# Making the skip gate of a chunk one stage earlier and keeping it in memory, in a pipelined Mamba block with a router

**Profiler page.** The page is one execution under the profiler, slowest core; times in us unless marked ns, Lnnn a source line. Parts: engine busy times, 40 slices in busy tenths (PEclk is TensorE's granted clock), DMA queues, the critical chain, the costliest instruction groups (busy, mean ns, idle before and its releaser), DMA issues.

```text
span 2177.1 us, 35466 instructions
## 1 busy us (share of the span) xinstructions
PE 1893.4 (87%) x12005; PEld 1585.3 (73%) x12005; DVE 1726.6 (79%) x2529; ACT 1716.2 (79%) x3404; POOL 1859.3 (85%) x1256
## 2 busy tenths in 40 slices
PE   5677777999999998999999898999989898989883
PEld 4566767878787786878778786978778686767551
DVE  3487878898898989888888988888898978888332
ACT  3489797979888897979889897988889798888221
POOL 1299999899999999999999999999989899999312
PEclk9999898999999999999999999999999999999995
DMA  5656566765766575765756585765757464645310
GB/s 174 209 189 212 184 212 206 241 215 190 242 201 223 170 265 175 245 220 184 253 177 228 186 269 177 226 227 183 250 162 250 149 229 166 218 151 184 116 49 20
DMA packets 234672, 425.92 MB, mean 196 GB/s; under 512 B 18623, under 2 KB 134907, under 8 KB 234491
## 3 DMA queue, kind: packets, MB, share of 16 engines
q1 hardware_dynamic: 234490, 423.65, 59.0%
HBM read 339.18 MB, written 84.41 MB: 195 GB/s over the span
## 4 chain that ended last, share of the span: by engine, by line
PE 31%; POOL 16%; DVE 15%; ACT 10%; issue 7%; DMA 7%; DVEq 0%; SPq 0%; POOLq 0%; ACTq 0%
DVE h L971 10%; POOL hc L613 9%; PE mixed L1363 6%; PE bank L1152 6%; PE y_sum L1157 6%; PE pair_bank L1283 4%; DMA c_all<-bc_dram 4%; ACT u_t L747 3%; PE routed L1337 3%; POOL operand L597 2%; DVE hv L1034 2%; ACT operand L728 2%; DMA dx_q<-dx_dram 2%; PE routed L1237 1%; DMA dx_dram<-dx 1%
## 5 line engine op out<-in xcount | busy, mean ns | idle before, releaser
L613 POOL TENSOR_TENSOR hc<-h,c_all 128x1024 f32<-128x1024 f32 x512 | 1205.0, 2367 | 83.0 <-DVE h L971 76.0
L971 DVE TENSOR_TENSOR_SCAN h<-operand,carry,bank 128x512 f32<-128x512 f32 x528 | 649.2, 1266 | 126.1 <-PE bank L1152 112.7
L747 ACT ACTIVATE u_t<-dx_t,lbc 128x256 f32<-128x256 f32 x1408 | 631.8, 498 | 19.0 <-PE bank L1152 18.9
L1157 PE MATMUL y_sum<-ident,hc 128*128 128x128 f32 x4096 | 601.6, 278 | 7.5 <-POOL hc L613 6.8
L1152 PE MATMUL bank<-ident,u_t 128*128 128x128 f32 x2816 | 448.6, 284 | 165.5 <-DVE h L971 162.6
L1152 PEld LDWEIGHTS bank<-ident,u_t 128*128 128x128 f32 x2816 | 336.3, 145 | 274.1 <-issue 176.3
L1157 PEld LDWEIGHTS y_sum<-ident,hc 128*128 128x128 f32 x4096 | 490.7, 144 | 47.1 <-issue 27.5
L728 ACT ACTIVATE operand<-delta_q,neg_a 128x512 f32<-128x512 f32 x704 | 480.0, 711 | 0.0
L597 POOL TENSOR_TENSOR operand<-dx_q,b_all 128x1024 f32<-128x1024 f32 x160 | 378.4, 2365 | 8.4 <-DMA b_all<-bc_dram 8.4
L728 ACT ACTIVATE bank<-delta_q,neg_a 128x512 f32<-128x512 f32 x320 | 218.1, 682 | 204.1 <-DVE h L971 203.7
L971 DVE TENSOR_TENSOR_SCAN h<-bank,carry,operand 128x512 f32<-128x512 f32 x240 | 295.8, 1268 | 27.4 <-POOL operand L597 17.0
(11 more groups left out here) (119 smaller groups left out, 1858.5 us busy)
## 6 DMA issues: line engine op xcount, KB each, us to landing
c_all<-bc_dram SPq DMA_DIRECT2D x256, 512.0 KB, 4.3
b_all<-bc_dram SPq DMA_DIRECT2D x160, 256.0 KB, 5.5
win<-in_L_attn_W_in SPq DMA_DIRECT2D x64, 512.0 KB, 6.0
wskip<-in_L_attn_W_skip SPq DMA_DIRECT2D x64, 512.0 KB, 6.5
x_dram<-x SPq DMA_DIRECT2D x64, 256.0 KB, 6.2
delta_dram<-delta SPq DMA_DIRECT2D x32, 512.0 KB, 7.6
dx_dram<-dx SPq DMA_DIRECT2D x32, 512.0 KB, 5.3
delta_q<-delta_dram SPq DMA_DIRECT2D x32, 512.0 KB, 5.9
```

The source lines that it names most:

```text
L613: nc.gpsimd.tensor_tensor(hc[:, number % 3], h[:, number % 3], c_all[:, j % 2, s % 2:s % 2 + 1].to_broadcast([P, 2, SPAN]), ALU.mult).then ...
L747: last = nc.scalar.activation(u_t[:, j % 2, b], dx_t[:, k, b], ACT.Copy, scale=lbc[:, stage % 2, b, DELTA + n:DELTA + n + 1])
L971: nc.vector.tensor_tensor_scan(h[:, number % 3, q], first, second, start, ALU.mult, ALU.add).then_inc(scan_done.sem, 1)
L1157: return matmul(to, lhsT=of, rhs=ident[:], is_transpose=True, start=start, stop=stop, skip_group_check=True)
```

**Starting point.**

| | before |
|---|---|
| median of 3 runs | 2184.91 us (2182.64 to 2185.52) |
| the profiled execution: its own time, and its span | 2178.91 us, 2177.1 us |
| busy: PE, DVE, ACT, POOL | 87%, 79%, 79%, 85% |
| DMA: moved in all, share of 16 engines | 425.92 MB, 59% |

**Reference program.**

```python
x = layernorm(resid); rn = x * rsqrt(mean(x*x) + EPS) * norm_w
skip = rn @ W_skip                                   # 512 -> 1024
xc = silu(conv4(rn @ W_in) + conv_b)                 # 512 -> 1024, causal, depthwise
delta = softplus(xc @ W_delta_1 @ W_delta_2 + b_delta_2)
Bm, Cm = xc @ W_B, xc @ W_C                          # 16 states each
h_l = h_(l-1) * exp(delta_l * A) + (delta_l * xc_l) * B_l ;  y_l = sum_n h_l * C_l
y_skip = (y + xc * W_D) * silu(skip)                 # the gate is silu(skip)
x1 = resid + layernorm(x + y_skip @ W_out)
scores = softmax(layernorm(x1) @ router_weight.T + router_bias); top 8 of 64
out = x1 + layernorm(layernorm(x1) * sum(top8) + top8 @ expert_bias)
```

**Patch.** The projection by W_skip, the tanh and the gate move from `mix` of chunk i-2 to `prep` of chunk i+2, in the same slots of a step. The gate (1 MB a chunk) is stored to `gate_dram` in four pieces behind slots 17, 20, 23 and 26 and is loaded in two halves into `ys` at slots 9 and 10 of the step whose `mix` uses it, four steps later; there `ys` is multiplied in place. `rnt` gets two buffers and is no longer stored and loaded (0.5 MB each way a chunk). The loads of W_skip follow `prep`. Of the core of the diff:

```diff
@@ -94,7 +94,7 @@
...
 
-    ahead = {"norm": i + 3, "prep": i + 2, "scan": i, "gate": i - 1, "mix": i - 2, "route": i - 3}
+    ahead = {"norm": i + 3, "prep": i + 2, "scan": i, "mix": i - 2, "route": i - 3}
     return tuple(job for job, chunk in ahead.items() if 0 <= chunk < CHUNKS)
...
@@ -126,7 +126,7 @@
...
     x_dram = nc.dram_tensor("x_dram", [2, P, ET, SPAN], F32).ap()
-    rnt_dram = nc.dram_tensor("rnt_dram", [NORMED, P, KD, T], F32).ap()
+    gate_dram = nc.dram_tensor("gate_dram", [GATES, P, ET, T], F32).ap()
     y_dram = nc.dram_tensor("y_dram", [2, 2, PAIRS, P, TB, QE], F32).ap()
...
@@ -151,7 +151,7 @@
...
         xn = sb("xn", P, TB, D)
-        rnt, rnt_gate = sb("rnt", P, KD, T), sb("rnt_gate", P, KD, T)
+        rnt = sb("rnt", P, 2, KD, T)
         kept = sb("kept", P, KEPT, 4, TB)
...
@@ -216,12 +216,10 @@
...
 
-        gate_rnt_loaded = loads_of("gate_rnt_loaded", "gate", 1)
         x_loaded = loads_of("x_loaded", "norm", 1)
...
         rn_turned, rnt_ready = signal("rn_turned", "norm", 2), signal("rnt_ready", "norm", 2)
-        rnt_stored = loads_of("rnt_stored", "norm", 1)
         win_loaded = [loads_of(f"win_loaded{k}", "prep", 2) for k in range(2)]
...
@@ -236,10 +234,12 @@
...
         x_stored = [loads_of(f"x_stored{k}", "prep", 2) for k in range(2)]
-        wskip_loaded = [loads_of(f"wskip_loaded{k}", "mix", 2) for k in range(2)]
+        wskip_loaded = [loads_of(f"wskip_loaded{k}", "prep", 2) for k in range(2)]
         acc_loaded = [loads_of(f"acc_loaded{k}", "mix", 2) for k in range(2)]
-        skip_done, thg_ready = signal("skip_done", "mix", PAIRS), signal("thg_ready", "mix", PAIRS)
-        gate_ready = signal("gate_ready", "mix", PAIRS)
+        skip_done, thg_ready = signal("skip_done", "prep", PAIRS), signal("thg_ready", "prep", PAIRS)
+        gate_ready = signal("gate_ready", "prep", PAIRS)
+        gate_stored = [loads_of(f"gate_stored{k}", "prep", 2) for k in range(2)]
+        gate_loaded = [loads_of(f"gate_loaded{k}", "mix", 1) for k in range(2)]
         y_turned, ys_ready = signal("y_turned", "mix", PAIRS), signal("ys_ready", "mix", PAIRS)
...
@@ -501,17 +501,29 @@
...
                                 sp.dma_start(xn[:], rows(i + 3)).then_inc(x_loaded.sem, 16)
-                            if "gate" in jobs_now and s == 25:
-                                if v := due(sp, rnt_stored, t - 4, 1):
-                                    sp.wait_ge(rnt_stored.sem, v)
-                                if v := due(sp, skip_done, t, PAIRS):
-                                    sp.wait_ge(skip_done.sem, v)
-                                sp.dma_start(rnt_gate[:], rnt_dram[(i - 1) % NORMED]).then_inc(gate_rnt_loaded.sem, 16)
+                            if "mix" in jobs_now and s in (9, 10):
+                                eh = s - 9
+                                of = slice(eh * HALF, (eh + 1) * HALF)
+                                for stored in gate_stored:
+                                    if v := due(sp, stored, t - 4, eh + 1):
+                                        sp.wait_ge(stored.sem, v)
+                                if v := due(sp, out_done, t - 1, TB):
+                                    sp.wait_ge(out_done.sem, v)
+                                sp.dma_start(ys[:, of], gate_dram[(i - 2) % GATES, :, of]).then_inc(
+                                    gate_loaded[eh].sem, 16)
                             if "mix" in jobs_now and s == 20:
...
                             if "prep" in jobs_now:
+                                for p in range(PAIRS):
+                                    if s == 3 * p + 17:
+                                        if v := due(sp, gate_ready, t, p + 1):
+                                            sp.wait_ge(gate_ready.sem, v)
+                                        if v := due(sp, gate_loaded[p // 2], t + 4 - GATES, 1):
+                                            sp.wait_ge(gate_loaded[p // 2].sem, v)
+                                        sp.dma_start(gate_dram[(i + 2) % GATES, :, 2 * p:2 * p + 2], thg[:, p % 2]).then_inc(
+                                            gate_stored[p % 2].sem, 16)
                                 for p in range(PAIRS):
...
@@ -545,12 +557,6 @@
...
                                                             dx_stored[eh].sem, 16)
-                            if "norm" in jobs_now and s == 18:
-                                if v := due(sp, rnt_ready, t, 2):
-                                    sp.wait_ge(rnt_ready.sem, v)
-                                if v := due(sp, gate_rnt_loaded, t - NORMED + 4, 1):
-                                    sp.wait_ge(gate_rnt_loaded.sem, v)
-                                sp.dma_start(rnt_dram[(i + 3) % NORMED], rnt[:]).then_inc(rnt_stored.sem, 16)
                             if "route" in jobs_now and s == 47:
...
@@ -795,12 +801,12 @@
...
                                         act.wait_ge(rn_turned.sem, v)
-                                    if v := due(act, in_done, t, ET):
+                                    if v := due(act, in_done, t - 1, ET):
                                         act.wait_ge(in_done.sem, v)
-                                    if v := due(act, rnt_stored, t - 1, 1):
-                                        act.wait_ge(rnt_stored.sem, v)
+                                    if v := due(act, skip_done, t - 1, PAIRS):
+                                        act.wait_ge(skip_done.sem, v)
                                     for j in range(2):
-                                        last = nc.scalar.activation(rnt[:, k + j, :],
+                                        last = nc.scalar.activation(rnt[:, (i + 3) % 2, k + j, :],
                                                                     mixed[:, j * T:(j + 1) * T],
...
@@ -838,6 +844,17 @@
...
                                         last.then_inc(delta_ready.sem, 1)
+                                for p in range(PAIRS):
+                                    if s == 3 * p + 16:
+                                        if v := due(act, skip_done, t, p + 1):
+                                            act.wait_ge(skip_done.sem, v)
+                                        if v := due(act, gate_stored[p % 2], t, p // 2):
+                                            act.wait_ge(gate_stored[p % 2].sem, v)
+                                        if v := due(act, logits_done, t - 1, 1):
+                                            act.wait_ge(logits_done.sem, v)
+                                        nc.scalar.activation(thg[:, p % 2].rearrange("p e t -> p (e t)"),
+                                                             routed[:], ACT.Tanh,
+                                                             scale=0.5).then_inc(thg_ready.sem, 1)
                                 if s == 17:
...
@@ -858,17 +875,6 @@
...
                             if "mix" in jobs_now:
-                                for p in range(PAIRS):
-                                    if s == 3 * p + 16:
-                                        if v := due(act, skip_done, t, p + 1):
-                                            act.wait_ge(skip_done.sem, v)
-                                        if v := due(act, ys_ready, t, p - 1):
-                                            act.wait_ge(ys_ready.sem, v)
-                                        if v := due(act, logits_done, t - 1, 1):
-                                            act.wait_ge(logits_done.sem, v)
-                                        nc.scalar.activation(thg[:, p % 2].rearrange("p e t -> p (e t)"),
-                                                             routed[:], ACT.Tanh,
-                                                             scale=0.5).then_inc(thg_ready.sem, 1)
                                 if s == 27:
...
@@ -900,8 +906,8 @@
...
                                         act.wait_ge(logits_done.sem, v)
-                                    if v := due(act, ys_ready, t, PAIRS):
-                                        act.wait_ge(ys_ready.sem, v)
+                                    if v := due(act, gate_stored[b], t, 2):
+                                        act.wait_ge(gate_stored[b].sem, v)
                                     nc.scalar.activation(h2t[:, b].rearrange("p k t -> p (k t)"), routed[:],
...
@@ -1049,28 +1055,25 @@
...
                                         last.then_inc(conv_done.sem, 1)
-                            if "mix" in jobs_now:
                                 for p in range(PAIRS):
...
                                             dve.wait_ge(thg_ready.sem, v)
-                                        if v := due(dve, ys_ready, t, p - 1):
-                                            dve.wait_ge(ys_ready.sem, v)
                                         nc.vector.scalar_tensor_tensor(
...
                                             op1=ALU.mult).then_inc(gate_ready.sem, 1)
```

(25 more changed lines are left out.)

**Outcome.** The kernel now needs 0.72% more time.

The changed kernel takes 2199.86 us (median of 7 runs, 2193.2 to 2204.62), the kernel before 2184.91 us on the same chip. The ratio is 1.0072 with a 95% interval of 1.0058 to 1.0087: slower by 15 us. The profiled execution of the changed kernel took 2200.28 us, at its median; that of the kernel before, 2178.91 us, lies 6 us under its median.

The account below looks back on a forecast made before the run. The prediction took the scanning steps to be bound by POOL, whose product waits mostly for the scan on DVE. Its terms, -10 + 16 + 3 + 2, were summed to 11 us slower; it forecast 2194 us, range 2179 to 2208.

Parts of the forecast that it names:

- the way to the other side: PE's idle time in the filling hides most moved projections (6 us lost, not 16), emptying gives 8 us a step: about 2178 us.
- Filling: Before the first scan, four projections (14.8 us) join PE's queue in the preparation chain: 8 us for each of two chunks, 16 lost.
- hidden behind waits is perhaps half: In the filling, perhaps half of the added work hides behind waits, leaving 8 us lost for each of two chunks.
- Table loads: In the filling, tanh between two softplus pairs adds two more ACT table loads of 1.28 us.
- Steps 0 and 1: These steps get projections beside a scan: about 3 us lost.
- Traffic: A net 1 MB more a chunk, over transfers taking 59% of the engines' time, costs about 2 us through loads of C.
- Emptying: In steps 16 and 17, without gate work, the output projection starts earlier: about 5 us back in each, 10 us in all.
- the last pair would wait for its load of y: In emptying, without gate work, this load's some 4 us transfer sets the wait; the output projection starts near 2057.

**Why the prediction was right in its total and where it was wrong.**

**Main cause.** The changed kernel is slower because the first scan starts at 138.4 us instead of 113.2. While the pipeline fills, nothing scans until two chunks are prepared, and the change puts four projections by W_skip a chunk (14.8 us of TensorE) into TensorE's program order, between the matmuls for B, C and delta. The stretch from a chunk's last x to its last dx grows from 11.5 to 21.4 us and from 12.3 to 22.7 us: 20.3 of the 25.2 us. With the gates of these two chunks left out, the first scan starts at 113.6 us and the kernel takes 2177.6 us, 22 under the changed kernel and 0.3% under the kernel before (0.9969, 0.9955 to 0.9984). With their gate work moved behind delta, both stretches are 12.3 and 12.1 us again, and the first scan starts at 129.7 us. TensorE's time is not the whole of it: with the projection cut to a quarter, some 22 of the 29.6 us of matmuls less ahead of the first scan, only 12.6 of the 25.2 us come back, since then a turn of ScalarE through the tanh stands in the chain. The Trainium skill, page "PSUM — Partial Sum Buffer", section "Engine vs sequencer instructions", says that matmuls start and complete in program order; the trace agrees, as the group for delta that is ready to go stands behind a projection of 3.62 us.

**The total.** Predicted were 2194 us, between 2179 and 2208, and slower as the likeliest; measured were 2199.86. The direction and the reason hold. Of the four terms, though, each was off, and that the total came near is partly luck, as they made up for one another: -10, +16, +3 and +2 were forecast, and -5.5, +25.2, +8.8 and -7.6 stand in the traces, with +0.5 elsewhere: 21.4 us between the traces, 15 between the medians. The forecast's sum does not meet its figures either: 11 us on 2184.91 are 2196 and not 2194, and the way to the other side adds up to -5 us, or 2180, and not 2178.

**Filling, predicted +16, measured +25.2.** The mechanism was right and the size was not. The step that failed is "hidden behind waits is perhaps half". Of the 14.8 us a chunk, some 4.6 hid in the two stretches from x to dx (14.8 less 9.9 and less 10.4), a third. Two smaller parts had no term: a load of W_in for chunk 1 lands 6.9 us after issue instead of 4.2 (TensorE idle 3.50 us ahead of it), and the stretch with the loads ahead of the first scan is 1.8 us longer. That they come from the gate's traffic is supported by a kernel that stores every gate twice: there the load lands after 8.7 us, the wait for W_in is 5.97 us and the first scan starts at 143.6 us. The loads of W_skip and the stores were not told apart.

**Table loads, named as a cost, cost nothing in the filling.** The change adds four loads of 1.28 us there. With a copy in place of the tanh they are gone and the first scan starts at 139.4 us, no earlier. They hide behind the projection; only with the projection cut to a quarter (first scan at 125.8 us) does ScalarE's turn from softplus to tanh and back stand in the chain. The Trainium skill, page "ScalarE: Activation LUTs", section "What ACT_TABLE_LOAD costs", adds a drain of about 1380 ns to a load of 1283 ns, 2.66 us for a switch. The trace has the load at 1.28 us and the next function starting 1.30 us after the load starts (62.55 and 63.85 us); here the measurement decides.

**Steps 0 and 1, predicted +3, measured +8.8** in the two traces. The size is uncertain. In two other kernels whose steps 0 and 1 hold the same work as in the changed kernel (the gates of chunks 0 and 1 left out, and the tanh replaced by a copy) the two steps took 229.4 and 224.1 us, against 221.3 in the kernel before and 223.4 in that kernel with one load moved. The means are 227.9 and 222.3 us, so the loss was more likely some 5.5 us, an estimate from these five traces; the lowest of the one kind and the highest of the other are only 0.8 us apart. That the projections beside a scan are the cause is not shown: with the projection cut to a quarter the two steps took 225.0 us, which lies within the spread of the whole one.

**Traffic, predicted +2, measured -7.6 in steps 2 to 13,** where both the added and the removed transfers run. Here the sign was wrong. The forecast priced the megabytes and did not ask where the removed transfer stood. The old kernel issued a load of 512 KB in slot 25, one slot ahead of the loads of delta and dx for the next scan. Moving that load alone to slot 30 in the kernel before gives 2175.0 us, 0.4% faster (0.9958, 0.9943 to 0.9972), steps 2 to 13 in 1465.0 us instead of 1471.1, and 9.9 us of waiting for dx ahead of TensorE's matmuls instead of 18.3. The changed kernel has 1463.5 us and 11.8 us there, and its loads of dx in slot 26 land after 6.6 to 7.9 us, as with the one load moved (6.4 to 7.6), instead of 8.1 to 8.7. So its 7.6 us very likely have the same cause; no run put that load back into the changed kernel. Megabytes do cost: another 16.8 MB of stores cost 10 us, of which 5.2 in the filling; how the rest is spread is within what single traces vary by.

**Emptying, predicted -10, measured -5.5.** That the last pair would wait for its load of y was right: TensorE sat idle 6.42 and 5.27 us for the last two of them. The output projection started 20.8 us after the product z of the step before, against 25.5 us in the kernel before, 4.7 us saved where 5 were forecast, and 5.1 in the last step. What failed is that this gain would be kept. Through those waits the granted clock was at its lower level (1.2 GHz), and the output projection began at it. The stretches of the changed kernel, columns PE, PEld, DVE, ACT, POOL busy, PEclk, DMA share, GB/s:

```profile
2070.00:2084.00 14.00, 2.23 (x8) 1.43 (x8) 2.88 (x7) 4.13 (x6) 7.38 (x10) 0.50 0.38 132
2084.00:2088.00 4.00, 3.46 (x7) 1.93 (x8) 0.49 (x1) 0.81 (x2) 0.00 (x0) 0.52 0.21 66
2088.00:2094.00 6.00, 6.00 (x18) 2.87 (x17) 0.00 (x0) 0.70 (x2) 0.00 (x0) 1.00 0.00 0
```

In the kernel before the stretches up to and behind the start of the output projection had 0.96 and 1.00:

```profile
2048.00:2062.00 14.00, 10.47 (x50) 8.50 (x48) 5.27 (x10) 3.70 (x7) 3.69 (x5) 0.96 0.62 201
2062.00:2066.00 4.00, 3.64 (x12) 1.91 (x13) 0.31 (x1) 2.20 (x4) 0.00 (x0) 1.00 0.96 349
```

From its first matmul to the first z of the step the output projection took 9.7 us instead of 8.1, so of the 4.7 us 3.1 were left. In the last step it took 10.7 us instead of 8.1, at a granted clock of 0.50 for its first 5 us, and of the 5.1 us 2.5 were left. The other five kernels that make the gate early have 9.7 to 11.0 us there, and the kernel before with one load moved has 8.1.

**What to carry to other kernels.**

Moving work to an earlier stage of a software pipeline moves it from the emptying into the filling; price it at both ends by the chain that each end has, and assume that little of it hides when it stands in program order between short dependent matmuls. When a change removes a transfer, look at what was issued right behind it: here the place of one load of 512 KB was worth 9.4 us, more than the 5.5 us that the emptying gave back, and it could be had by changing one slot number. To tell apart the parts of such a net change, take out the moved work at one end alone (here the gates of two chunks out of sixteen).

**What the runs showed of the hardware that was not expected.**

- A load of 512 KB issued in the slot before two others of 512 KB cost the kernel 0.4% against the same load four slots behind them, at a mean DMA share of 59%.
- Where work was taken from TensorE in a stretch with waits, the granted clock was lower for what followed: 0.50 over 14 us in which it was busy for 2.23 us, and the next two matmuls of 512 columns took 2.08 us instead of 1.13.
- Steps 0 and 1 took between 224.1 and 230.1 us in three kernels whose work there is the same, so a difference of some 5 us in one stretch of two single traces is no finding by itself.
